# A reordered first stage, wider stores of q and k, and an output written by index in a transformer kernel of four layers

## The chip, the cores and the metric

The kernel runs on one core of one Trainium2 chip. The metric is the device time of one execution in microseconds, taken as the median of several executions.

## The reference

The input x holds 2 sequences of 1024 rows of 256 numbers, the context 2 x 77 rows of 256. Four layers follow each other; each takes the layer norm of x and adds its result to x. The first and third are cross attention to the context, the second contains a causal attention and a mixture of experts of its own, the fourth is a mixture of experts with one expert for each row.

```python
def ffn0(x):                       # g1, g2: gains of the RMS norms
    x = x + mha(rmsnorm(x, g1))    # 16 heads of 16, rotated q and k, causal
    return x + moe(rmsnorm(x, g2)) # 8 experts, the best two for each row
def ffn1(x):
    top1 = argmax(x @ Wg + bg)     # 8 experts, hidden size 1024
    h = relu(x @ W1[top1] + b1[top1])
    return h @ W2[top1] + b2[top1]
x = x + xattn0(layernorm(x), ctx)  # one head: softmax(q k'/16) v
x = x + ffn0(layernorm(x))
x = x + xattn1(layernorm(x), ctx)  # 16 heads
x = x + ffn1(layernorm(x))
```

## The kernel before

Everything is float32 except the parts of q and k described below. The 2048 rows lie in `X` as 16 tiles of 128; the first stage takes them in four chunks of 512. Each engine has its own program, written out by hand, and semaphores set the order between engines. Each DMA is issued by one engine's queue, in that queue's order: most by SP, those with indices by GpSimd.

**First stage (lines 1376 to 1455 on TensorE).** First the context's keys are multiplied into one small matrix `A0` and a row `CB0`, the values into `V0` (L1385 to L1397). For a chunk, DVE takes the mean and variance of the rows (`stats1`), GpSimd the reciprocal root (`rstd`), DVE the normalised rows `Z` (`normed1`). TensorE transposes them (L1405, `rows_T1`), and multiplies with `A0` for the scores of each tile (L1415) and with a row of ones for the bias (L1417, `scores1`). ScalarE makes the weights, TensorE transposes them (L1425, `weights_T1`) and multiplies with V (L1431, `heads1`). DVE adds that to `X` (L945, `add_heads`) and normalises a second time (L957 to L968, `normed2`, which writes `U` and, as plain rows, `H`). TensorE transposes `U` (L1405, copied by ScalarE in L762), and projects it to q, k (L1442, `project`) and the attention's values (L1450, `values`).

DVE multiplies q and k by the tables of the rotation (L936, `rope_part`), and GpSimd makes sums and differences of these (L612, L616). The result is split into three bf16 parts: ScalarE casts (`hi`, L747, and `mid`, L751), GpSimd subtracts (L618, L623). SP stores each part in four DMAs to `qk_dram` (L459, `send_parts`), so twelve a chunk, each with a slowest dimension of 4 on the DRAM side, and later loads them in another layout (L468, `load_qk`), for one step of stage two in six DMAs with 48, 32 and 16 leading rows for Q and for K.

**Second stage.** Causal attention in 8 steps (2 sequences x 4 groups of 4 heads) of three buffers. For a step TensorE makes score units for the maxima (L1482), DVE reduces them (L1003), and the row maxima, transposed, are copied in L1019 and sent by SP into the rows of Q behind its parts (L475, `load_max_rows`), so that TensorE's score product (L1497) subtracts them. ScalarE takes the exponential, TensorE the weighted sum (L1510). `clear()`, which fills the tables of the expert layers `xe_dram` and `xs_dram` with zeros, is issued by SP after the first chunk's parts.

**Last stage.** GpSimd scatters the normalised rows `H` by expert into `xs_dram` (L695), 16 DMAs of 128 rows of 1024 bytes. 23 tiles of 128 rows follow: SP loads one (L566) and sends one (L570), TensorE transposes (L1829), multiplies with W1 (L1841) and W2 (L1849), DVE evacuates with the bias added (L1356) into `YB5`, which SP stores in `ys_dram`. Loads and stores stand alternately in SP's program:

```python
for n in range(2):
    j = 2 * it + n
    sp.wait_ge(m5_xT, j + 1)
    load_tile(j + 2, n)
    send_tile(j, n)        # waits for the evacuation of tile j
```

At the end GpSimd gathers 16 tiles of 128 rows from `ys_dram` (L702), DVE adds them to `X` in four passes (L1374), and SP stores the output (L586).

## Time and profile before

| | |
|---|---|
| median of 3 runs | 1244.65 us (1239.31 to 1251.5) |
| the profiled execution | 1246.8 us, its span 1245.0 us |
| mean granted clock of TensorE | 0.812 of full speed |
| TensorE busy | 897.4 us (72%), its weight loads 616.2 us (49%) |
| DVE, ScalarE, GpSimd busy | 549.3, 316.5, 190.0 us (44, 25, 15%) |

The span goes from the first to the last instruction that the profiler saw; the 1.8 us between it and the time lie outside. Busy time is an average over stages with different limits, so stretches are looked at singly: the first stage, its border to the second, the second's eight steps, the tiles of the last, and what follows them.

### The profile page before, as it was taken

The numbers are of one execution on the slowest core, as the hardware profiler recorded it, in microseconds if no ns is written. First come the engines' busy times: TensorE is split into PE (matmuls) and PEld (weight loads), VectorE is DVE, ScalarE is ACT, GpSimd is POOL, SyncE is SP. The second block draws the span as 40 slices with busy tenths as digits, with TensorE's granted clock in tenths as the row PEclk, the third lists the DMA queues.
The fourth block names the chain that finished last, engine by engine and source line by source line (L and its number), as shares of the span: only waits on it lengthen the run. The fifth ranks groups of instructions, "written<-read, shape, count | busy, mean of one in ns | idle before, by whom it ended". The sixth has DMA issues, their size and how long they took to land. (4 is left out here: it accounts for less than half of the span.)

```text
span 1245.0 us, 15739 instructions
## 1 busy us (share of the span) xinstructions
PE 897.4 (72%) x5333; PEld 616.2 (49%) x5334; DVE 549.3 (44%) x1359; ACT 316.5 (25%) x431; POOL 190.0 (15%) x151
## 2 busy tenths in 40 slices
PE   4887771988598889864313994489889727999990
PEld 3555410333233343453202773267777627999980
DVE  2455580777576775234540110358454222333331
ACT  1122201444344445410000110133233103223310
POOL 0143604000000000000063002334010040000005
PEclk8576855999889999975556998689788557999995
DMA  5007651022302300360012343331000061111104
GB/s 174 1 19 219 124 125 53 1 52 53 53 1 52 53 2 15 89 279 1 0 57 92 127 137 95 110 97 34 1 1 1 1 224 36 37 38 34 34 27 138
DMA packets 60045, 83.59 MB, mean 67 GB/s; under 512 B 9687, under 2 KB 50012, under 8 KB 58201
## 3 DMA queue, kind: packets, MB, share of 16 engines
q1 hardware_dynamic: 52569, 69.26, 19.7%
q0 software_dynamic: 4608, 10.99, 2.9%
q10 hardware_dynamic: 2816, 2.62, 0.6%
q8 instruction: 36, 0.59, 0.2%
q14 instruction: 16, 0.13, 0.0%
HBM read 58.13 MB, written 25.95 MB: 68 GB/s over the span
## 5 line engine op out<-in xcount | busy, mean ns | idle before, releaser
L1003 DVE TENSOR_REDUCE REG<-PS 128x1 f32<-128x512 f32 (+3 forms) x304 | 189.9, 658 | 105.1 <-PE PS L1485 90.3
L780 ACT ACTIVATE REG<-PS 128x1024 f32<-128x1024 f32 (+1 forms) x192 | 145.5, 808 | 171.5 <-PE PS L1500 131.2
L1482 PE MATMUL PS<-XB,REG 96*128 96x512 bf16 (+3 forms) x384 | 120.3, 360 | 43.2 <-DVE REG L1003 28.5
L1497 PE MATMUL PS<-REG,XB 99*128 99x512 bf16 (+3 forms) x384 | 93.8, 335 | 29.1 <-DMA REG<-REG 28.5
L1482 PEld LDWEIGHTS PS<-XB,REG 96*128 96x128 bf16 x384 | 38.9, 101 | 133.3 <-DVE REG L1003 104.0
L1349 DVE TENSOR_SCALAR XF<-PS,XB 128x128 f32<-128x128 f32 x184 | 49.7, 343 | 98.6 <-PE PS L1841 98.6
L1841 PEld LDWEIGHTS PS<-XF,H 128*128 128x128 f32 x736 | 88.1, 197 | 2.8 <-issue 1.7
L1841 PE MATMUL PS<-XF,H 128*128 128x128 f32 x736 | 88.5, 280 | 1.1 <-ACT XF L872 1.1
L1849 PE MATMUL PS<-REG,XF 128*128 x368 | 84.8, 383 | 1.3 <-DVE XB L1356 0.9
L1510 PE MATMUL PS<-REG 128*32 128x512 f32 (+3 forms) x768 | 82.4, 502 | 0.0
L1849 PEld LDWEIGHTS PS<-REG,XF 128*128 128x128 f32 x368 | 68.0, 190 | 11.5 <-issue 1.9
L1497 PEld LDWEIGHTS PS<-REG,XB 99*128 99x128 bf16 x384 | 37.0, 100 | 64.6 <-issue 31.3
L1205 DVE TENSOR_SCALAR REG<-PS 128x1280 f32<-128x1280 f32 x8 | 11.9, 1491 | 104.0 <-PE PS L1674 104.0
L877 ACT ACTIVATE H<-REG 128x2048 f32 x23 | 43.9, 1910 | 49.4 <-DMA xs_dram<-H,XB 36.8
L1485 PE MATMUL PS<-CB 128*128 128x128 bf16 x256 | 54.5, 239 | 0.0
L1500 PE MATMUL PS<-CB 128*128 128x128 bf16 x256 | 50.4, 225 | 0.0
L662 POOL DMA_INDIRECT REG<-ye_dram,REG x32 | 33.0, 1032 | 109.1 <-DMA ye_dram<-REG 100.0
L1779 PEld LDWEIGHTS PS<-XB,XF 128*128 128x128 f32 x320 | 47.1, 218 | 4.8 <-issue 1.3
L1730 PE MATMUL PS<-XB,REG 128*128 128x308 f32 (+2 forms) x128 | 43.5, 489 | 6.7 <-DVE XB L1266 4.5
L1779 PE MATMUL PS<-XB,XF 128*128 128x34 f32 (+1 forms) x320 | 48.1, 296 | 0.0
L702 POOL DMA_INDIRECT H<-ys_dram,XB x16 | 16.8, 1049 | 190.3 <-DMA ys_dram<-XB 185.7
L1683 PE MATMUL PS<-REG 128*128 128x256 f32 (+1 forms) x192 | 44.6, 385 | 1.0 <-issue 1.0
(249 smaller groups left out, 1310.5 us busy)
## 6 DMA issues: line engine op xcount, KB each, us to landing
REG<-w_dram SPq DMA_DIRECT2D x16, 1024.0 KB, 11.7
qk_dram<-REG SPq DMA_DIRECT2D x48, 128.0 KB
REG<-w1e_dram SPq DMA_DIRECT2D x8, 512.0 KB, 3.6
...
XF<-xs_dram SPq DMA_DIRECT2D x23, 128.0 KB, 2.0
ys_dram<-XB SPq DMA_DIRECT2D x23, 128.0 KB, 1.7
```

What stands on the lines that cost most here:

```text
L780: nc.scalar.activation(PB[:, k % 2, 2 * pair:2 * pair + 2, q0:CW], s_ps[pair][:, :, q0:CW], ACT.Exp, scale=0.25).then_inc(s_sfree, 1)
L1003: last = nc.vector.reduce_max(MXP[:, h0:h0 + nh, i, int(not masked)], src, AX.X)
L1349: last = nc.vector.tensor_scalar(HT5[:, n, f, :], hT5_ps[n][:, f, :], B1C[:, ds(e * FC1 + f, 1)], 0.0, ALU.add, ALU.max)
L1482: last = nc.tensor.matmul(dst, QT[0:QROWS, n, h0 + h, i * P:(i + 1) * P], KT[0:QROWS, n, h0 + h, k0:k0 + w], start=True, stop=not masked)
L1485: last = nc.tensor.matmul(dst[:, w - P:w], identb, mask_q, start=False, stop=True)
L1497: last = nc.tensor.matmul(dst, KT[0:AROWS, n, hh, j * P:(j + 1) * P], QT[0:AROWS, n, hh, c * CW + q0:(c + 1) * CW], start=True, stop=not m ...
L1500: last = nc.tensor.matmul(dst[:, 0:P], identb, mask_k, start=False, stop=True)
L1510: last = nc.tensor.matmul(PS[VW * h:VW * (h + 1), 6, q0:CW], VS[:, n, j, h, :], PB[:, k % 2, h, q0:CW], start=(j == 0), stop=(j == CT * (c ...
L1683: last = nc.tensor.matmul(ye_ps[0:w, t, :], HTE[:, n, f, t * P:t * P + w], W2E[:, n, f, :], start=(f == 0), stop=(f == FC0 - 1))
L1779: last = nc.tensor.matmul(o4f_ps[:, h0 * HW:h1 * HW], PT4[:, j, :], VBD[:, c // CPB, j, 0:h1 - h0, :].rearrange("p h n -> p (h n)"), start ...
L1841: last = nc.tensor.matmul(hT5_ps[n][:, f, :], W1C[n][:, k, f * P:(f + 1) * P], XT5[:, n, k, :], start=(k == 0), stop=(k == KC - 1))
L1849: last = nc.tensor.matmul(y5_ps, HT5[:, n, f, :], W2S[:, ds(at, 1), f, :].squeeze(1), start=(f == 0), stop=(f == FC1 - 1))
```

## The change

The first stage becomes a pipeline over three chunks: while one chunk has its second normalisation and projection, the next one has its scores, and the one after that its first normalisation and transposes; the projection of k and the values of a chunk move behind the product with V of the next chunk. `project` is called with a row `r`, so that q's two halves lie before and after other work. The scores of a chunk get their bias by one product over all four tiles instead of one for each tile. ScalarE's queue loads the context's weights, and the first load of `X` is split.

`qk_dram` holds the groups of heads inside the rows, so that a store has 128 leading rows. Each part has a semaphore of its own for its stores. `load_qk` reads the same values with the slowest dimension of 8. `clear()` moves behind the first `load_max_rows`, and fills wider rows out of a buffer `FILL`.

`H` and `X` now lie side by side in `ROWS`, with eight copies of the row's number behind them; the scatter sends all 2080 bytes. In the last stage SP loads a tile's normalised rows and, separately, the rest (`XR5`: residual and number). DVE adds the bias to the residual ahead of the evacuation, the evacuation adds both, and GpSimd writes the 128 rows into the output by their numbers. Filler rows carry the bits of 1.0 as their number, which is above the last row's, and are skipped. The gathers, the last additions and `ys_dram` are gone.

```diff
...
-qk_dram = nc.dram_tensor("qk_dram", (2, NS, PARTS, 2, 32, S), bf16, kind="Internal").ap()
+qk_dram = nc.dram_tensor("qk_dram", (2, B, PARTS, 2, NG * 32, S), bf16, kind="Internal").ap()
...
-xs_dram = nc.dram_tensor("xs_dram", (SLOTS1, D), f32, kind="Internal").ap()
-ys_dram = nc.dram_tensor("ys_dram", (SLOTS1, D), f32, kind="Internal").ap()
...
-X = sb("X", [P, NT, D])
-H = sb("H", [P, NT, D])
+xs_dram = nc.dram_tensor("xs_dram", (SLOTS1, 2 * D + 8), f32, kind="Internal").ap()
+RW = 2 * D + 8
+ROWS = sb("ROWS", [P, NT, RW])
+H, X, IDS = ROWS[:, :, 0:D], ROWS[:, :, D:2 * D], ROWS[:, :, 2 * D:RW].bitcast(i32)
...
+    sp.dma_start(CB[:], const_b_in).then_inc(ld_one, 16)
+    sp.dma_start(KT[QROWS:AROWS].rearrange("p n h (a t) -> p (n h a) t", t=P),
+                 const_b_in[0:PARTS, 3 * P:4 * P].unsqueeze(1).to_broadcast([PARTS, BUFS * GH * S // P, P])).then_inc(ld_one, 16)
     def clear():
         sp.wait_ge(s_zero, 1)
...
+        for r0 in range(0, SLOTS0, 4 * P):
+            m = min(4, (SLOTS0 - r0) // P)
+            sp.dma_start(xe_dram[r0:r0 + m * P].rearrange("(a p) d -> p a d", p=P), FILL[:, 0:m, 0:D]).then_inc(s_fill, 16)
+        for r0 in range(0, SLOTS1, 4 * P):
+            m = min(4, (SLOTS1 - r0) // P)
+            sp.dma_start(xs_dram[r0:r0 + m * P].rearrange("(a p) d -> p a d", p=P), FILL[:, 0:m, :]).then_inc(s_fill, 16)
+        sp.dma_start(ye_dram[SLOTS0:SLOTS0 + 1], FILL[0:1, 0, 0:D]).then_inc(s_fill, 16)
...
     def send_parts(c):
...
                 for r in range(2):
                     at = n if a else PARTS - 1 - n
-                    sp.dma_start(qk_dram[a, b * NG:(b + 1) * NG, at, r, :, cc * CW:(cc + 1) * CW],
-                                 PARTB[:, n, a, r, :]).then_inc(s_qkst, 16)
+                    sp.dma_start(qk_dram[a, b, at, r, :, cc * CW:(cc + 1) * CW],
+                                 PARTB[:, n, a, r, :]).then_inc(s_st[n], 16)
...
     def load_qk(s, n):
+        b, g = s // NG, s % NG
...
         for run in RUNS:
             for a, buf, p0 in ((0, QT, PARTS - run), (1, KT, 0)):
...
-                             src[s, p0:p0 + run].rearrange("p r c -> (p r) c")).then_inc(ld_qk[n], 16)
+                src = qk_dram[a, b, p0:p0 + run, :, 32 * g:32 * (g + 1)].rearrange("p r (i h) t -> i (p r) (h t)", h=GH)
+                sp.dma_start(buf[row:row + run * HD, n].rearrange("p h t -> p (h t)"), src).then_inc(ld_qk[n], 16)
...
-    send_parts(0)
-    clear()
-    for c in range(1, CPB):
+    def parts_stored(chunks):
+        for n in range(PARTS):
+            sp.wait_ge(s_st[n], 16 * 4 * chunks)
+    for c in range(CPB):
         send_parts(c)
-    sp.wait_ge(s_qkst, 16 * 12 * CPB)
-    load_qk(0, 0)
-    sp.dma_start(KT[QROWS:AROWS].rearrange("p n h (a t) -> p (n h a) t", t=P),
-                 const_b_in[0:PARTS, 3 * P:4 * P].unsqueeze(1).to_broadcast([PARTS, BUFS * GH * S // P, P])).then_inc(ld_tab, 16)
-    for n in range(1, BUFS):
+    parts_stored(CPB)
+    for n in range(BUFS - 1):
         load_qk(n, n)
-    for c in range(CPB, NCH):
+    send_parts(CPB)
+    load_qk(BUFS - 1, BUFS - 1)
+    for c in range(CPB + 1, NCH):
         send_parts(c)
     load_max_rows(0, 0)
-    sp.wait_ge(s_qkst, 16 * 12 * NCH)
+    parts_stored(NCH)
+    clear()
...
-    def load_tile(j, n):
-        sp.dma_start(XS5[:, n], xs_dram[ds(j * P, P)]).then_inc(ld_xs[n], 16)
...
-    def send_tile(j, n):
-        sp.wait_ge(m5_ys, j + 1 + FIRST)
-        sp.dma_start(ys_dram[ds(j * P, P)], YB5[:, n]).then_inc(m5_out[n], 16)
...
-    for c in range(NCH):
-        sp.wait_ge(s_fin, c + 1)
-        sp.dma_start(out.rearrange("b (t p) d -> p (b t) d", p=P)[:, c * CT:(c + 1) * CT], X[:, c * CT:(c + 1) * CT, :]).then_inc(s_out, 16)
-    sp.wait_ge(s_out, 16 * NCH)
...
+    def load_z(j):
+        sp.dma_start(XS5[:, j % 2], xs_tiles[j, :, 0:D]).then_inc(ld_xs[j % 2], 16)
+    def load_residual(j):
+        sp.dma_start(XR5[:, j % 2], xs_tiles[j, :, D:RW]).then_inc(ld_xr5[j % 2], 16)
+    for j in range(2):
+        load_z(j)
+        load_residual(j)
+    for j in range(NT1 - 2):
+        sp.wait_ge(m5_xT, j + 1)
+        load_z(j + 2)
+        if j:
+            sp.wait_ge(s_outr[(j - 1) % 2], 16 * ((j - 1) // 2 + 1))
+            load_residual(j + 1)
+    j = NT1 - 3
+    sp.wait_ge(s_outr[j % 2], 16 * (j // 2 + 1))
+    load_residual(j + 2)
...
+    def rotate(c, a):
...
+        pool.wait_ge((s_rq, s_rt)[a], c + 1)
+        if c:
+            pool.wait_ge(s_lo, c)
+        nc.gpsimd.tensor_tensor(ROT[:, a, 0, :], RT[:, 0, a], RT[:, 1, a], ALU.subtract).then_inc(s_rot, 1)
+        nc.gpsimd.tensor_tensor(ROT[:, a, 1, :], RT[:, 2, a], RT[:, 3, a], ALU.add).then_inc(s_rot, 1)
...
+    def lo(c):
+        pool.wait_ge(s_mid, c + 1)
+        if c:
+            pool.wait_ge(s_st[2], 16 * 4 * c)
+        nc.gpsimd.tensor_tensor(part[:, 2], rotf, part[:, 1], ALU.subtract).then_inc(s_lo, 1)
...
-    for c in range(NCH + 1):
...
-        if c:
-            pool.wait_ge(s_rt, c)
-            if c > 1:
-                pool.wait_ge(s_lo, c - 1)
-            chain(nc.gpsimd.tensor_tensor(ROT[:, :, 0, :], RT[:, 0], RT[:, 1], ALU.subtract))
...
-            nc.gpsimd.tensor_tensor(ROT[:, :, 1, :], RT[:, 2], RT[:, 3], ALU.add).then_inc(s_rot, 1)
...
+    for c in range(NCH):
+        if c > 1:
+            lo(c - 2)
+        rstd2(c)
+        if c:
+            rotate(c - 1, 0)
+            rotate(c - 1, 1)
...
+        if s == BUFS:
+            chain(nc.gpsimd.memset(FILL, 0.0))
+            nc.gpsimd.memset(FILL[:, :, 2 * D:RW], 1.0).then_inc(s_zero, 1)
...
     for t in range(NT):
...
-                                     in_=H[:, t, :], in_offset=None, bounds_check=SLOTS1 - 1,
+                                     in_=ROWS[:, t, :], in_offset=None, bounds_check=SLOTS1 - 1,
                                      oob_is_err=True).then_inc(s_scat5, 16)
-    pool.wait_ge(s_scat5, 16 * NT)
-    pool.wait_ge(m5_out[0], 16 * ((NT1 + 1) // 2) + FIRST)
-    pool.wait_ge(m5_out[1], 16 * (NT1 // 2) + FIRST)
-    for t in range(NT):
-        nc.gpsimd.indirect_dma_start(out=H[:, t, :], out_offset=None, in_=ys_dram,
-                                     in_offset=bass.IndirectOffsetOnAxis(ap=IDX5[:, t:t + 1], axis=0),
-                                     bounds_check=SLOTS1 - 1, oob_is_err=True).then_inc(s_gat5[t // CT], 16)
+    out_rows = out.rearrange("b s d -> (b s) d")
+    for j in range(NT1):
+        n = j % 2
+        pool.wait_ge(m5_ys, j + 1 + FIRST)
+        nc.gpsimd.indirect_dma_start(out=out_rows, out_offset=bass.IndirectOffsetOnAxis(ap=XR5[:, n, D:D + 1].bitcast(u32), axis=0),
+                                     in_=YB5[:, n], in_offset=None, bounds_check=B * S - 1,
+                                     oob_is_err=False).then_inc(s_outr[n], 16)
...
 def _(act):
     for primed in (me_out, me_ys):
         act.sem_inc(primed, FIRST)
+    for a, b in ((ctxT, ctxT_in), (wk0, wk0_in), (bk0, bk0_in)):
+        act.dma_start(a, b).then_inc(ld_k, 16)
+    for a, b in ((wq0T, wq0T_in), (bq0, bq0_in), (wv0, wv0_in), (bv0, bv0_in.partition_broadcast(P))):
+        act.dma_start(a, b).then_inc(ld_w, 16)
+    act.wait_ge(ld_k, 16 * 3)
...
-        act.wait_ge(s_rot, c + 1)
...
-            act.wait_ge(s_qkst, 16 * 12 * c)
+        act.wait_ge(s_rot, 4 * (c + 1))
+        if c:
+            act.wait_ge(s_st[0], 16 * 4 * c)
...
     for c in range(NCH):
         if c:
             evac_v(c - 1)
-        if c + 1 < NCH:
...
         act.wait_ge(s_uT, c + 1)
...
+        if c + 2 < NCH:
+            evac_zT(c + 2)
+        if c + 1 < NCH:
...
-    act.wait_ge(s_lo, NCH)
-    act.wait_ge(s_qkst, 16 * 12 * NCH)
     act.sem_inc(s_sfree, 2)
...
-            dve.wait_ge(s_rot, c)
+            dve.wait_ge(s_rot, 4 * (c - 1) + 2 * a + 2)
...
     for c in range(NCH):
+        if c:
+            rope_part(c - 1, 0)
         add_heads(c)
+        if c:
+            rope_part(c - 1, 1)
...
         if c + 1 < NCH:
             maxima(c + 1)
...
-            stats1(c + 2)
-        rope_part(c, 0)
-        if c + 2 < NCH:
             normed1(c + 2)
-        rope_part(c, 1)
+        plain_rows(c)
...
-    dve.wait_ge(s_lo, NCH)
-    dve.wait_ge(s_qkst, 16 * 12 * NCH)
-    dve.wait_ge(s_fill, 16 * NFILL)
...
-    def evac_y5(j, n, it, e):
+    def residual_b2(n, it, e):
+        dve.wait_ge(ld_xr5[n], 16 * (it + 1))
+        chain(nc.vector.tensor_tensor(XR5[:, n, 0:D], XR5[:, n, 0:D], B2B[:, ds(e, 1), :].squeeze(1), ALU.add))
...
+    def evac_y5(j, n, it, first=False):
         dve.wait_ge(m5_y, j + 1 + FIRST)
-        dve.wait_ge(m5_out[n], 16 * it + FIRST)
-        nc.vector.tensor_tensor(YB5[:, n], y5_ps, B2B[:, ds(e, 1), :].squeeze(1), ALU.add).then_inc(m5_ys, 1)
+        if not first:
+            dve.wait_ge(s_outr[n], 16 * it)
+        nc.vector.tensor_tensor(YB5[:, n], y5_ps, XR5[:, n, 0:D], ALU.add).then_inc(m5_ys, 1)
...
-    for c in range(NCH):
-        dve.wait_ge(s_gat5[c], 16 * CT)
-        xc = X[:, c * CT:(c + 1) * CT, :]
-        nc.vector.tensor_tensor(xc, xc, H[:, c * CT:(c + 1) * CT, :], ALU.add).then_inc(s_fin, 1)
...
-    pe.wait_ge(ld_w, 16 * 7)
+    pe.wait_ge(ld_k, 16 * 3)
...
+    pe.wait_ge(ld_w, 16 * 4)
...
+        nc.tensor.matmul(sc_ps[:, :, 0:LK], ones_row, CB0[:, b * LK:(b + 1) * LK].unsqueeze(1).to_broadcast([1, CT, LK]),
+                         start=True, stop=False)
         for t in range(CT):
             for k in range(KC):
-                nc.tensor.matmul(sc_ps[:, t, 0:LK], ZT[:, k, t * P:(t + 1) * P], A0[:, k, b * LK:(b + 1) * LK],
-                                 start=(k == 0), stop=False)
-            last = nc.tensor.matmul(sc_ps[:, t, 0:LK], ones_row, CB0[:, b * LK:(b + 1) * LK], start=False, stop=True)
+                last = nc.tensor.matmul(sc_ps[:, t, 0:LK], ZT[:, k, t * P:(t + 1) * P], A0[:, k, b * LK:(b + 1) * LK],
+                                        start=False, stop=(t == CT - 1 and k == KC - 1))
...
     def heads1(c):
         pe.wait_ge(s_pTs, c + 1)
+        if c + 1 < NCH:
+            pe.wait_ge(s_zTs, c + 2)
...
-    def project(c, a):
-        pe.wait_ge(s_uTs, c + 1)
-        if a == 0 and c:
-            pe.wait_ge(s_vs, c)
-        for r in range(2):
-            for k in range(KC):
-                m = 2 * a + r
-                last = nc.tensor.matmul(qk_ps[:, a, r, :], wqk[:, k, m * P:(m + 1) * P], UT[:, k, :],
-                                        start=(k == 0), stop=(k == KC - 1))
-        last.then_inc((s_q, s_k)[a], 1)
+    def project(c, a, r):
...
+    pe.wait_ge(ld_c, 16)
...
-    rows_T1(Z, zT_ps, s_z, s_zT, 0)
     scores1(0)
+    rows_T1(Z, zT_ps, s_z, s_zT, 1)
     weights_T1(0)
...
     for c in range(NCH):
         heads1(c)
         if c:
+            for r in range(2):
+                project(c - 1, 1, r)
             values(c - 1)
-        if c + 1 < NCH:
-            pe.wait_ge(s_var2, c + 1)
-            rows_T1(Z, zT_ps, s_z, s_zT, c + 1)
-        if c:
             pe.wait_ge(s_rt, c)
         rows_T1(U, uT_ps, s_u, s_uT, c)
         if c + 1 < NCH:
             scores1(c + 1)
-        project(c, 0)
+        project(c, 0, 0)
+        if c + 2 < NCH:
+            pe.wait_ge(s_var2, c + 1)
+            rows_T1(Z, zT_ps, s_z, s_zT, c + 2)
         if c + 1 < NCH:
             weights_T1(c + 1)
-        project(c, 1)
+        project(c, 0, 1)
+    for r in range(2):
+        project(NCH - 1, 1, r)
     values(NCH - 1)
...
```

On TensorE, in the first stage, from one chunk's product with V to the next. Before, the products L1431, then the values of the chunk before (L1450), the transposes of `U` and of the next `Z` together (L1405), four tiles' scores (L1415) and biases (L1417), of which the first two stand here, q's projection (L1442), the weights' transposes (L1425), k's projection:

```order
L1431 MATMUL PS<-REG 128x256 x4
L1450 MATMUL PS<-REG 128x256 x8
L1405 MATMUL PS<-CF,REG 128x128 x16
L1415 MATMUL PS<-REG 128x77 x2
L1417 MATMUL PS<-REG,CF 128x77
...
L1442 MATMUL PS<-REG 128x512 x4
L1425 MATMUL PS<-CF,REG 77x128 x4
L1442 MATMUL PS<-REG 128x512 x4
```

After, with L1474 the products with V, L1485 projections, L1494 values, L1445 transposes, L1453 the bias, L1457 the scores, L1466 the weights' transposes:

```order
L1474 MATMUL PS<-REG 128x256 x4
L1485 MATMUL PS<-REG 128x512 x4
L1494 MATMUL PS<-REG 128x256 x8
L1445 MATMUL PS<-CF,REG 128x128 x8
L1453 MATMUL PS<-REG,CF 128x4x77
L1457 MATMUL PS<-REG 128x77 x8
L1485 MATMUL PS<-REG 128x512 x2
L1445 MATMUL PS<-CF,REG 128x128 x8
L1466 MATMUL PS<-CF,REG 77x128 x4
L1485 MATMUL PS<-REG 128x512 x2
```

k's projection and the values of the chunk before now stand between the products with V and the transposes of `U`; the transposes of the next-but-one chunk stand between the halves of q.

On SP, at the border of the stages. Before, the end of the third step's loads (L468), the third and the fourth chunk's parts (L459), the first and second row maxima (L475) and the next loads:

```order
L468 DMA XB<-qk_dram 16x4096
L459 DMA qk_dram<-REG 4x32x512 [waits p1_hi]
L459 DMA qk_dram<-REG 4x32x512 x3
L459 DMA qk_dram<-REG 4x32x512 [waits p1_mid]
...
L459 DMA qk_dram<-REG 4x32x512 [waits p1_lo]
L459 DMA qk_dram<-REG 4x32x512 x3
L475 DMA REG<-REG 3x32x128 [waits p2_maxT]
L475 DMA REG<-REG 3x32x128 [waits p2_maxT,p1_qkst]
L468 DMA REG<-qk_dram 48x4096 [waits p2_scoresT]
```

After, the end of the third step's loads (L472), the fourth chunk's parts (L462), the row maxima (L478) and the clearing writes (L448 to L452):

```order
L472 DMA XB<-qk_dram 16x1x4096
L462 DMA qk_dram<-REG 128x512 [waits p1_hi]
L462 DMA qk_dram<-REG 128x512 x3
...
L462 DMA qk_dram<-REG 128x512 [waits p1_lo]
L462 DMA qk_dram<-REG 128x512 x3
L478 DMA REG<-REG 3x32x128 [waits p2_maxT]
L448 DMA xe_dram<-REG 128x4x256 [waits p1_part2_stored,zeros_made,p1_part1_stored,p1_part0_stored]
L448 DMA xe_dram<-REG 128x4x256 x4
L451 DMA xs_dram<-REG 128x4x520 x5
L451 DMA xs_dram<-REG 128x3x520
L452 DMA ye_dram<-REG 1x256
L478 DMA REG<-REG 3x32x128 [waits p2_maxT]
```

The third step's loads moved between the third and the fourth chunk's parts, and twelve clearing writes stand between the first and the second step's row maxima.

## Rows read from the trace of the kernel before

**Rows 1.** Windows: stretch, length, busy (count) PE, PEld, DVE, ACT, POOL; clock; DMA; GB/s

```profile
1035.00:1212.00 177.00, 174.16 (x1148) 159.90 (x1147) 59.00 (x206) 50.15 (x44) 0.00 (x0) 0.99 0.10 32
1212.00:1245.00 33.00, 0.32 (x2) 0.00 (x0) 5.33 (x5) 0.00 (x0) 16.79 (x16) 0.58 0.43 131
```

**Rows 2.** Timeline, TensorE and ScalarE, first stage: start, busy, what, [idle before].

```profile
11.44 2.39 PE L1385 MATMUL PS<-REG 128*128 128x154 f32 x8 [11.44 <-DMA REG<-bv_dram]
...
31.95 3.75 PE L1431 MATMUL PS<-REG 77*128 77x256 f32 x8 [0.78 <-ACT REG L730]
...
51.19 6.41 PE L1442 MATMUL PS<-REG 128*128 128x512 f32 x8
57.88 3.60 PE L1442 MATMUL PS<-REG 128*128 128x512 f32 x8
61.31 1.89 PE L1431 MATMUL PS<-REG 77*128 77x256 f32 x8
...
73.32 1.94 PE L1405 MATMUL PS<-CF,REG 128*128 128x128 f32 x8 [4.20 <-DVE REG L964]
75.30 1.02 ACT L762 ACTIVATE REG<-PS 128x1024 f32<-128x1024 f32 x1 [5.11 <-PE PS L1405]
75.96 0.70 PE L1417 MATMUL PS<-REG,CF 1*128 1x77 f32 x2
76.59 1.13 PE L1415 MATMUL PS<-REG 128*128 128x77 f32 x4
...
126.07 1.89 PE L1431 MATMUL PS<-REG 77*128 77x256 f32 x8
...
150.22 3.62 PE L1450 MATMUL PS<-REG 128*128 128x256 f32 x16
```

**Rows 3.** Timeline, DVE, first stage; GpSimd's L616 runs beside it from 69.72 to 72.06.

```profile
57.71 2.48 DVE L936 TENSOR_TENSOR REG<-PS,REG 128x512 f32<-128x512 f32 x4 [3.73 <-PE PS L1442]
...
64.19 1.66 DVE L945 SCALAR_TENSOR_TENSOR X<-PS,SM,X 128x256 f32<-128x256 f32 x4
...
67.81 0.16 DVE L957 TENSOR_SCALAR SM<-MV 128x4 f32<-128x4 f32 x1
...
69.79 3.39 DVE L964 TENSOR_SCALAR REG<-X,MV,SM 128x256 f32<-128x256 f32 x4 [1.82 <-POOL SM L600]
...
73.10 1.37 DVE L968 TENSOR_SCALAR H<-X,MV,SM 128x256 f32<-128x256 f32 x4
```

**Rows 4.** Timeline, the border of the first and second stages.

```profile
183.53 0.22 DVE L1019 COPY REG<-PS 96x128 bf16<-96x128 bf16 x1 [0.50 <-PE PS L1525]
...
188.03 1.91 ACT L747 ACTIVATE REG<-REG 128x2048 bf16<-128x2048 f32 x1 [32.94 <-DMA qk_dram<-REG]
...
211.48 0.58 PE L1497 MATMUL PS<-REG,XB 99*128 99x512 bf16 x1 [27.99 <-DMA REG<-REG]
...
249.54 0.75 SPq L475 DMA_DIRECT2D REG<-REG  x1
```

**Rows 5.** Windows of 4 us, with the columns of the first group.

```profile
112.00:116.00 4.00, 4.00 (x15) 3.31 (x15) 0.00 (x0) 0.28 (x1) 3.64 (x1) 0.50 1.04 340
132.00:136.00 4.00, 0.00 (x0) 0.00 (x0) 2.10 (x8) 0.67 (x3) 3.14 (x2) 0.90 0.27 89
164.00:168.00 4.00, 3.63 (x13) 1.19 (x12) 3.57 (x7) 0.00 (x0) 0.00 (x0) 0.50 0.99 184
```

**Rows 6.** Waits from 1035 to 1212 (total, times, longest); DMA issues (KB, us to land).

```profile
PEld PS L1829 <- DMA XF<-xs_dram: 3.0, 11, 0.4
...
XF<-xs_dram SPq DMA_DIRECT2D x23, 128.0 KB, 2.0
...
xs_dram<-H,XB POOLq DMA_INDIRECT x16, 2.8
```

**Rows 7.** Timeline, the scatter's last issue and the last evacuation.

```profile
1028.82 0.98 POOL L695 DMA_INDIRECT xs_dram<-H,XB  x1 [0.30 <-issue]
...
1212.48 0.42 DVE L1356 TENSOR_TENSOR XB<-PS,XB 128x256 f32<-128x256 f32 x1 [4.15 <-PE PS L1849]
```

147 lines of the change are left out of this document (77 added, 70 removed).

## The prediction

> **What bounds the kernel now.** I read the windows of the stages first, then the order of time inside the first stage, at its border to the second, and at the end. The last stage is TensorE's own time (busy 174.16 of 177 us, at full clock), and the change takes no product out of it. After it come 33 us in which TensorE does nothing and GpSimd is busy for 16.79 [rows 1]: the gathers, the addition and the output. In the first stage four chunks follow each other. The products with V begin at 31.95, 61.31 and, in the last chunk, 126.07, and the last matmul stage ends at 150.22 + 3.62 = 153.84 [rows 2]: 31.4 us a chunk, then 27.8. It is a chain through all engines, and part of it runs at half clock: the same eight projection matmuls take 6.41 us at 1.2 GHz and 3.60 us at 2.4 GHz [rows 2]. At the border to the second stage TensorE waits 27.99 us, until 211.48, for the DMA of the row maxima; DVE had them ready at 183.75. ScalarE meanwhile waited 32.94 us for stored parts before it could cast the last chunk's first part [rows 4]. So the max rows wait on SP behind the last chunk's parts, these behind the casts, and those behind the stores of the chunk before.
>
> **The change, part by part.** The sum is made against the profiled execution: span 1245.0, time 1246.8 us, which is 2.2 above the median 1244.65.
>
> *Start.* The context's products begin at 11.44, when the last weight has landed [rows 2]. Now ScalarE's queue loads these weights beside SP's, and the first product waits for three of seven. I estimate 6 to 7 us for its start, so 5 gained. A tile's scores take 1.70 us (0.63 for the bias pair, from 75.96 to 76.59, and about 1.07 for the four products, whose row of 1.13 reaches into the next pair [rows 2]). With one bias product a chunk of about 0.7 us this is 4 x 1.07 + 0.7 = 5.0 instead of 6.8: 1.8 gained. Against this, the second chunk's transposes (1.94 [rows 2]) and what is left of its normalisation now precede the first product with V: 2.6 lost. **Sum: 4 gained.**
>
> *Chunks.* The chain from one product with V to the next, with the rows' durations: heads 1.9, residual and statistics on DVE 3.8 (64.19 to 67.97), k's rotation products 2.5, second normalisation 2.0 (it takes 3.39 where GpSimd runs beside it and about 1.4 alone [rows 3]), U's transposes 1.9, scores 5.0, half of q's projection 3.2, the next-but-one chunk's transposes 1.9, the weights' transposes 1.0 (half of the eight), q's other half 3.2: 26.4 us [rows 2, 3]. While DVE works for its 8.3 us, TensorE has k's projection and the values of the chunk before (3.60 + 3.62 at full clock), which formerly stood elsewhere; that is where TensorE's idle time goes, and next late is TensorE itself. 31.4 - 26.4 = 5.0, three times: **15 gained.** After the last heads product: 1.9 + 3.8 + 2.5 + 2.0 + 1.9 + 1.0 for the copy of U + 3 x 3.6 = 23.9 with q at full clock, 26.7 with q at half; I take 25.8 against 27.8: **2 gained.** If the clock stays full in the sparse parts too (0.9 less for U's transposes, 2.4 for scores, 2.8 for q, 0.9 and 0.5 for the other transposes), a chunk's chain is 18.9, though GpSimd's long passes can hold DVE as the 3.39 shows; so the stage gains at most some 37. If all of it ran at half clock, TensorE's own work would be 3.75 + 4 x 3.2 + 7.2 + 2 x 1.9 + 5.0 + 1.0 = 33.6 a chunk, and nothing would be gained. I stay near the mixed case, since dense projections turn fast after 6.41 us and values run at full clock [rows 2]. The first stage: **21 gained, bounds 8 and 37.** Two waits are new: heads waits until the following chunk's transposes are copied (behind it stand all of TensorE's products; the copy comes before the weights' copy that heads waits for anyway, so nothing), and GpSimd's third part waits for its own stores of a chunk earlier (long landed).
>
> *Border to stage two.* Parts go out as 128 leading rows instead of 4. While they are stored now, 0.27 of the 16 engines are busy at 89 GB/s; loads of Q and K use 0.99 at 184 GB/s and other clearing writes 1.04 at 340 [rows 5]. On all engines twelve stores take about 5 us instead of 18. The last chunk's casts no longer wait for all twelve stores of the chunk before, and only two steps' loads, not three, stand ahead of the parts of that chunk before. From the end of the first stage the first row maxima take 183.75 - 153.84 = 30 us; the last parts need rotation, two casts and two subtractions, 15 to 17 us, so SP is at the max rows before DVE. What remains is one DMA's latency: about 4 of the 28 us, **24 gained.** ScalarE and GpSimd no longer wait for the stores either, but TensorE's start was later than theirs, so nothing more. If loads or stores are slow in the queue, up to 10 of the 24 stay. The clearing writes are moved behind the first max rows, and they grow to 8.7 MB: at 340 GB/s 26 us. SP issues the second step's max rows only after them. Their cover is the first step: before, 249.54 - 211.48 = 38 us lay between the two [rows 4]. Cost 0; without that cover, the rest of 26.
>
> *Last stage.* SP now loads a tile's rows without waiting for the product of the tile before: 11 waits of 3.0 us in all go [rows 6], **2 gained.** DVE has one more addition of 128x256 (0.42 [rows 7]) in each tile of 7.7 us (177 / 23 [rows 1]), ahead of the evacuation and while TensorE works: 0. The scattered rows double to 2080 B. GpSimd's 16 issues of 0.98 us [rows 7] set that stretch, not the bytes; I take **1 lost**, bounds 0 and 16 (each issue twice as long).
>
> *End.* The last evacuation ends at 1212.90, so 32.1 us remain to 1245.0 [rows 7]. Now they hold one indirect write, 0.98 + 2.8 us [rows 6, 7], and SP's closing wait, estimated at 1.8: 5.6. **26.5 gained**, bounds 24 and 28. Gathers, additions and the output's DMAs, all in this tail, go.
>
> Sum: 21 + 24 + 2 - 1 + 26.5 = 72.5; 1246.8 - 72.5 = **1174**.
>
> **The rivals.** *Full clock through the first stage*: for it speaks that TensorE's gaps almost vanish, against it that scores are sparse and never ran fast here; 37 instead of 21 gives 1158.
>
> *Loads at half rate.* They now have 8 leading rows where they had 48, 32 and 16. If the leading rows set the engines, as 4 rows did with 0.27, half of the engines load, and 1.57 MB take 17 us instead of 8.5 (184 GB/s [rows 5]). In the steps that is hidden in some 37 us; at the border two steps' loads stand ahead of the parts on SP, and 17 us more would leave 10 of the wait: 1184. Against it: 16 engines at 184 GB/s carry 11.5 each, the four at 89 carry 20, so eight may well reach the same total. The Trainium skill, DMA: Bandwidth & Descriptors, section "Why a DMA increments its semaphore by 16 and not by 1", says that a DMA uses the largest number of engines up to 16 that divides the slowest dimension of both sides: four for the stores, with which the 0.27 agrees, and sixteen after; but eight for the new loads. By that rule alone, with the rate per engine as it is, the sum would be 1184; with the rate that the four reach, 1174.
>
> *DVE and GpSimd hold the first stage*: GpSimd's four short passes and its two long ones lie beside the normalisations, each of which may lose 2 us or more as with the 3.39 [rows 3]; 10 instead of 21 gives 1185.
>
> *Longer scatter*: twice the time for each of 16 issues, 1190.
>
> *Slower than before*: SP waits for tile j-1's output write before it loads tile j+2's and later rows. After a product the write should be done in 0.42 + 0.98 + 2.8 = 4.2 us, the next load 2.4 later (2.0 to land [rows 6] and an estimated 0.4 to issue), and the rows are needed after one and a half tiles, 11.5 us: slack 4.9. A write longer than 9.1 us costs its excess in each of some 21 tiles; from 12.5 us on the whole gain is gone, and at 13.5 us the time is 1174 + 21 x 4.4 = 1266. Against it: the scatter's writes by the same queue land in 2.8.
>
> **How the numbers follow.** Forecast 1174: 0.45. Full clock 0.15, loads at half rate 0.15, DVE and GpSimd 0.13, longer scatter 0.09, slower 0.03. The range runs from the full-clock case, 1157, to two of the late cases together, 1174 + 10 + 13 = 1197. About 1% is what a measurement of this kernel can tell from no change; only the last rival lies above: faster 0.96, within 0.01, slower 0.03.
>
> **What would show it.** In the profile after: scores about 5 us a chunk or less, products with V 24 to 28 us apart, the last of the first stage at about 133; DMA share near 1 while parts are stored; TensorE's wait for the max rows 3 to 6 us; no waits on rows in the last stage; the end 5 to 6 us after the last evacuation. It is wrong if the max rows still wait for the queue, if chunks stay at 30 us, or if output writes hold the tiles.

## The result and the profile after

The changed kernel takes 1171.1 us (median of 4 runs, 1164.79 to 1174.37) against 1246.9 us for the kernel before, a ratio of 0.939 (95% interval 0.935 to 0.943). Ratios are taken from fast runs alone, and a slow run (1626.34 us at a granted clock of 0.542), one of ten of the experiment with the loads ahead of the stores, is left out there and of its median. The forecast was 1174. Its profiled execution has a span of 1172.5 and a time of 1174.4 us, 72.4 less than that of before. The program falls into eight stretches, cut at events that both traces have:

| stretch | before, us | after, us | gained | forecast |
|---|---|---|---|---|
| start to the first product with V | 31.95 | 28.25 | 3.7 | 4 |
| three chunks, to the last product with V | 94.12 | 78.51 | 15.6 | 15 |
| from there to the end of the last values | 27.77 | 29.94 | -2.2 | 2 |
| to the first score product of stage two | 57.64 | 31.62 | 26.0 | 24 |
| to the first issue of the last scatter | 797.96 | 796.86 | 1.1 | 0 |
| to the first transpose of a tile | 23.87 | 24.27 | -0.4 | -1 |
| to the end of the last evacuation | 179.59 | 172.60 | 7.0 | 2 |
| to the end of the span | 32.1 | 10.5 | 21.6 | 26.5 |

The sum agrees with the forecast to 0.1 us, though three of its terms missed by 4 to 5 us each: they cancel, which is luck. The fifth stretch shows how far single executions differ: it is nearly the same work in every kernel here and takes 787 to 803 us in the fourteen profiled executions, and 9.6 us less than in the changed kernel where only the store of the last tile differs.

Last products, and what follows them, in windows of the changed kernel; the columns are those of [rows 1]:

```profile
989.00:1162.00 173.00, 170.17 (x1150) 159.43 (x1150) 67.08 (x230) 52.03 (x46) 21.59 (x22) 0.98 0.16 47
1162.00:1172.50 10.50, 0.00 (x0) 0.00 (x0) 0.06 (x1) 0.00 (x0) 0.98 (x1) 0.70 0.00 0
```

TensorE counts as busy for 98% of the tiles, as before, though for nearly the same products it is now 170.17 us and was 174.16 [rows 1]. GpSimd's 16.79 us of the tail have become 0.98. But 10.5 us are left in which hardly anything but this last write's issue is busy.

The first stage, TensorE, from the third product with V to the end (L1474 products with V, L1485 projections, L1494 values, L1445 transposes, L1453 and L1457 bias and scores):

```profile
80.19 1.89 PE L1474 MATMUL PS<-REG 77*128 77x256 f32 x8
81.92 3.60 PE L1485 MATMUL PS<-REG 128*128 128x512 f32 x8
85.36 3.62 PE L1494 MATMUL PS<-REG 128*128 128x256 f32 x16
94.01 1.94 PE L1445 MATMUL PS<-CF,REG 128*128 128x128 f32 x8 [5.03 <-DVE REG L992]
95.87 1.39 PE L1453 MATMUL PS<-REG,CF 1*128 1x308 f32 x2
97.19 3.70 PE L1457 MATMUL PS<-REG 128*128 128x77 f32 x16
100.69 3.70 PE L1485 MATMUL PS<-REG 128*128 128x512 f32 x4
104.39 0.82 PE L1466 MATMUL PS<-CF,REG 128*77 128x128 f32 x4
105.05 1.88 PE L1485 MATMUL PS<-REG 128*128 128x512 f32 x4
106.76 1.89 PE L1474 MATMUL PS<-REG 77*128 77x256 f32 x8
...
123.64 9.60 PE L1485 MATMUL PS<-REG 128*128 128x512 f32 x16 [1.11 <-ACT REG L789]
133.08 3.62 PE L1494 MATMUL PS<-REG 128*128 128x256 f32 x16
```

This chunk takes 26.6 us, and the three take 26.2 on average, 31.4 before [rows 2]. A wait of 5.03 us for the second norm is left, and behind it the transposes, the scores and the first half of q run slower: that half takes 3.70 us, the other 1.88. The window over that stretch, with the columns of [rows 1]:

```profile
94.00:104.00 10.00, 9.99 (x30) 6.63 (x30) 3.04 (x6) 3.82 (x9) 4.06 (x1) 0.50 0.16 52
```

TensorE is busy throughout, and the granted clock is 0.50, its lower level of 1.2 GHz.

The same chunk on DVE (L964 k's rotation products, L992 the second norm):

```profile
86.86 2.47 DVE L964 TENSOR_TENSOR REG<-PS,REG 128x512 f32<-128x512 f32 x4
89.26 4.61 DVE L992 TENSOR_SCALAR REG<-ROWS,MV,SM 128x256 f32<-128x256 f32 x4
```

And on GpSimd (L612 and L613 the rotations):

```profile
87.03 1.64 POOL L603 TENSOR_TENSOR SM<-SM,CF 128x8 f32<-128x8 f32 x1 [1.33 <-DVE SM L985]
88.64 1.27 POOL L612 TENSOR_TENSOR REG<-REG 128x512 f32<-128x512 f32 x1
89.87 1.31 POOL L613 TENSOR_TENSOR REG<-REG 128x512 f32<-128x512 f32 x1
91.14 1.31 POOL L612 TENSOR_TENSOR REG<-REG 128x512 f32<-128x512 f32 x1
92.41 1.30 POOL L613 TENSOR_TENSOR REG<-REG 128x512 f32<-128x512 f32 x1
```

The norm takes 4.61 us with four rotations beside it, where before it took 3.39 with one long one beside it, and a like pass 1.37 alone [rows 3]. In the first chunk, where no rotation runs, it takes 1.38.

At the border of the stages, the copy of the row maxima on DVE and the first score product on TensorE:

```profile
165.12 0.22 DVE L1054 COPY REG<-PS 96x128 bf16<-96x128 bf16 x1 [0.49 <-PE PS L1574]
...
168.32 0.59 PE L1546 MATMUL PS<-REG,XB 99*128 99x512 bf16 x1 [3.23 <-DMA REG<-REG]
```

And SP's queue (L478 row maxima, L448 to L452 clearing writes):

```profile
165.37 0.84 SPq L478 DMA_DIRECT2D REG<-REG  x1
166.41 4.72 SPq L448 DMA_DIRECT2D xe_dram<-REG  x5
171.17 11.02 SPq L451 DMA_DIRECT2D xs_dram<-REG  x6
182.24 1.19 SPq L452 DMA_DIRECT2D ye_dram<-REG  x1
207.08 0.78 SPq L478 DMA_DIRECT2D REG<-REG  x1
```

The wait is 3.23 us instead of 27.99 [rows 4]; SP is at the maxima as they appear. The second step's maxima go out at 207.08, 38.8 us after the first score product (38.1 before), 24 us after the last clearing write was issued: the cover holds. The last chunk's twelve stores go out from 142.67 to 154.67, as their parts become ready, so SP is free 10.7 us before the maxima are.

Loads of Q and K, and a stretch with stores of parts, in windows with the columns of [rows 1]:

```profile
120.00:124.00 4.00, 2.30 (x9) 1.93 (x10) 1.74 (x5) 1.43 (x2) 0.29 (x1) 0.50 0.51 186
144.00:148.00 4.00, 3.45 (x12) 0.94 (x11) 3.39 (x7) 1.19 (x1) 2.78 (x1) 0.50 0.67 242
```

The loads with 8 leading rows carry 186 GB/s at a mean engine share of 0.51, where it was 184 at 0.99 before [rows 5]: for the same busy time of the engines, twice as much. By the Trainium skill, DMA: Bandwidth & Descriptors, section "Why a DMA increments its semaphore by 16 and not by 1", eight leading rows go to eight engines, and the share of 0.51 agrees.

The end of the program, evacuation (DVE) and indirect write (GpSimd) of the last tile:

```profile
1161.63 0.42 DVE L1392 TENSOR_TENSOR XB<-PS,XF 128x256 f32<-128x256 f32 x1 [3.29 <-PE PS L1898]
1162.85 0.98 POOL L723 DMA_INDIRECT out_dram<-XB,XF  x1 [3.52 <-DVE XB L1392]
```

Among the DMA issues, the last number is the us to landing:

```profile
out_dram<-XB,XF POOLq DMA_INDIRECT x23, 2.4
```

The writes land about 2.4 us after their issue, and the last two move no rows at all (0.00 MB from 1155 us on), since with this input their tiles hold only filler. Yet the span ends at 1172.5, 8.7 us after the instruction's end. In the trace's records an instruction named DRAIN, which is not counted as busy, stands at the end of GpSimd's program, from 1162.63 to 1172.32; SP, which waits for the landing, is through at 1165.17.

### The profile page after: what moved, and what is told of

Read it like the earlier page. It is cut to its first block and busy times, and to the rows that moved or that the text cites. A ratio compares the mean times of both kernels' runs of the same rounds, so it can differ in the third digit from the quotient of the medians.

```text
span 1172.5 us, 15649 instructions
## 1 busy us (share of the span) xinstructions
PE 886.2 (76%) x5309; PEld 608.3 (52%) x5310; DVE 554.4 (47%) x1378; ACT 316.4 (27%) x431; POOL 198.6 (17%) x168
## 5 line engine op out<-in xcount | busy, mean ns | idle before, releaser
L1890 PEld LDWEIGHTS PS<-XF,ROWS 128*128 128x128 f32 x736 | 88.0, 196 | 2.8 <-issue 1.7
L1890 PE MATMUL PS<-XF,ROWS 128*128 128x128 f32 x736 | 88.4, 280 | 1.1 <-ACT XF L900 1.1
L1546 PEld LDWEIGHTS PS<-REG,XB 99*128 99x128 bf16 x384 | 37.5, 101 | 40.7 <-ACT REG L810 13.7
L905 ACT ACTIVATE ROWS<-REG 128x2048 f32 x23 | 44.0, 1911 | 49.6 <-DMA xs_dram<-ROWS,XB 37.0
L723 POOL DMA_INDIRECT out_dram<-XB,XF x23 | 22.6, 981 | 155.7 <-DVE XB L1392 155.7
```

Source lines behind the costliest of these rows:

```text
L1546: last = nc.tensor.matmul(dst, KT[0:AROWS, n, hh, j * P:(j + 1) * P], QT[0:AROWS, n, hh, c * CW + q0:(c + 1) * CW], start=True, stop=not m ...
L1890: last = nc.tensor.matmul(hT5_ps[n][:, f, :], W1C[n][:, k, f * P:(f + 1) * P], XT5[:, n, k, :], start=(k == 0), stop=(k == KC - 1))
```

## Experiments

The diffs are shortened to what matters. Unless it is said otherwise, each kernel is the changed one with the edit shown.

**The old layout of the parts.**

```diff
-qk_dram (2, B, PARTS, 2, NG * 32, S); stores 128x512; loads 8 x (p r) x 4096
+qk_dram (2, NS, PARTS, 2, 32, S);     stores 4x32x512; loads 48, 32, 16 x 4096
```

> The changed kernel with the table of q and k parts laid out as before (stores with 4 leading rows, loads with 48, 32 and 16), everything else as changed. Theory: at the border the leading rows of the stores are what counts, so most of the 26 us that the border gave comes back: the last chunk's first part is cast some 15 us later than in the changed kernel, the wait of TensorE for the first row maxima grows from 3.2 us to 15 to 25 us, and the kernel takes 1185 to 1195 us. Rival: the order on SP (clearing writes moved away, two steps' loads ahead instead of three, a semaphore for each part) did it; then the wait stays under 8 us and the time within 5 us of the changed kernel.

1192.7 us (ratio to before 0.959, 0.955 to 0.964). The first score product in its timeline:

```profile
184.30 0.59 PE L1546 MATMUL PS<-REG,XB 99*128 99x512 bf16 x1 [15.82 <-DMA REG<-REG]
```

Among its waits from 130 to 200 us (total, times, longest), ScalarE's for stores:

```profile
ACT REG L773 <- DMA qk_dram<-REG: 10.0, 1, 10.0
```

The first stage ends at 137.0, as in the changed kernel; the border then takes 47.3 us instead of 31.6. The last chunk's twelve stores stand on SP for 20.9 us (from 156.25), 12.0 in the changed kernel. So the layout, of stores and loads together, is 15.7 of the 26 gained there, and 10.3 come from elsewhere in the change. ScalarE's cast of the last chunk waits for stores again, but 10.0 us and not 32.9.

**The clearing writes back in the first stage.**

```diff
-parts_stored(NCH); clear()
+send_parts(0); clear()     # FILL in XF, filled at the start
```

> The changed kernel with the clearing writes back behind the first chunk's parts, from a block of the rows' buffer for stage two, which is filled at the start; all else as changed. Theory: of the 26 us that the border gave, the layout of the parts is 15.7, and the rest is the order of loads and parts on SP and the parts' own semaphores; the clearing writes, now some 25 us of transfers in the first stage, delay the second chunk's parts, but these are awaited only with the loads at 115 us; so the first scores come within 3 us of the changed kernel's 168.3. Rival: the moved clearing writes are the other 10 us of the border; then TensorE's wait for the first row maxima goes from 3.2 us to 8 us or more.

1169.0 us (0.939, 0.934 to 0.943). The wait for the first row maxima is the changed kernel's:

```profile
169.66 0.58 PE L1547 MATMUL PS<-REG,XB 99*128 99x512 bf16 x1 [3.22 <-DMA REG<-REG]
```

The border takes 31.6 us from the end of the first stage (138.1). With the new layout the place of the clearing writes costs nothing here; with the old one it was not tried. The other 10.3 us are then probably among the order of loads and parts on SP and the semaphores for each part; these were not taken apart.

**The last stage of before.**

```diff
-in_=ROWS[:, t, :]; load_z, load_residual; residual_b2; indirect write for each tile
+in_=H[:, t, :];    load_tile, send_tile; gathers, additions and output at the end
```

> The changed kernel with the last stage of before: rows of 1024 bytes scattered, stores of the tiles on SP, gathers, additions and output at the end; X and H apart again. Theory: the last stage is independent of the rest, so the tile loop (172.6 us from the first transpose to the last evacuation) goes back to 179.6 and the end after the last evacuation from 10.4 to 32.1 us, the scatter gives 0.4 back: 28.3 us more than the changed kernel, 1196 to 1203 us, and the first stage ends as in the changed kernel within 1 us. Rival: the rows' larger stride or the added DMAs cost something in the stages before; then the first stage or the middle gets shorter by over 2 us and the sum is under 1195 us.

1199.0 us (0.960, 0.951 to 0.969). The first stage ends at 136.9; the tiles take 179.9 us (989.45 to 1169.36), and 32.1 us follow. The last stage is worth what the table says, and the wider rows cost the other stages nothing that can be seen.

**The loads ahead of the stores, in the kernel before.**

```diff
 sp.wait_ge(m5_xT, j + 1)
 load_tile(j + 2, j % 2)
-send_tile(j, j % 2)
+if j: send_tile(j - 1, (j - 1) % 2)
```

> The kernel before with one edit: in the last stage SP issues the store of tile j - 1, not of tile j, behind the load of tile j + 2, so that no load stands behind an evacuation that is still to come. Theory: the 7.0 us that the change gained in the tile loop, where the named waits were 3.0 us, all come from late loads: a late load also keeps TensorE from loading the next weights during the last products; then the loop takes 172 to 174 us here instead of 179.6, and the kernel 1237 to 1241 us. Rival: only the named 3.0 us were the loads, the rest came from the stores and loads of the rows sharing the memory; then the loop stays at 176 us or more.

SP's loop is also written out, as in the change. 1236.8 us (0.994, 0.990 to 0.998). One period of its loop on TensorE, from one tile's transposes (L1826) to the next one's (L1846 second product, L1838 first product of the next tile):

```profile
1105.89 0.38 PE L1826 MATMUL PS<-CF,XF 128*128 128x128 f32 x2
1106.11 3.62 PE L1846 MATMUL PS<-REG,XF 128*128 x16
1109.57 3.73 PE L1838 MATMUL PS<-XF,H 128*128 128x128 f32 x32
1113.14 0.38 PE L1826 MATMUL PS<-CF,XF 128*128 128x128 f32 x2
```

A tile takes 7.25 us and the loop 172.5 (1029.12 to 1201.61), the gain of the change to 0.1 us. So the order of loads and stores was the 7.0 us, though the waits named 3.0 [rows 6]; what the branches of SP's loop had in it was not separated. Most of it had stood in TensorE's busy time: the loop's 1150 products count as 175.6 us busy before, 169.9 here and 170.2 in the changed kernel.

**The last tile without GpSimd.** The last of 23 tiles goes to a table that nobody reads, so rows that it holds would be missing in the output; with this input it holds only filler.

```diff
-for j in range(NT1):         # indirect writes
+for j in range(NT1 - 1):
+sp.dma_start(last_dram, YB5[:, (NT1 - 1) % 2])
```

> The changed kernel, but the last of the 23 tiles is stored by SP into a spare table in place of the indirect write by GpSimd, so rows that this tile holds are missing in the output. Theory: after GpSimd's last indirect write the program's end waits for GpSimd itself, about 8.5 us after that instruction's end, however early the data has landed; with tile 22 the last (its issue ends 4.5 us earlier) the end comes 4 to 5 us earlier after the last evacuation: about 6 us instead of 10.4. Rival: the 10.4 us are the landing of the last output write and a fixed close of the program, on whatever queue; then the end stays 9.5 to 11 us after the last evacuation.

1163.7 us (0.938, 0.931 to 0.945; not to be told from the changed kernel by time alone). The last indirect write on GpSimd:

```profile
1149.69 0.98 POOL L728 DMA_INDIRECT out_dram<-XB,XF  x1 [6.05 <-DVE XB L1397]
```

The last evacuation on DVE:

```profile
1152.97 0.42 DVE L1397 TENSOR_TENSOR XB<-PS,XF 128x256 f32<-128x256 f32 x1 [3.29 <-PE PS L1903]
```

And the span, by core:

```profile
core 0: 1159.3 us, clock 0.837
```

The end comes 5.9 us after the last evacuation, and 8.6 us after the end of GpSimd's last indirect write (1150.67), as it came 8.7 after it in the changed kernel and 8.1 in the kernel before (1235.84 + 1.01 to 1245.0). GpSimd's DRAIN ends at 1159.07 here and SP's wait for its last store at 1155.09; in the kernel before the DRAIN ends at 1244.77, 1.5 us after SP. The span follows GpSimd, not the data.

**GpSimd's rotations behind the second norm.**

```diff
 if c:
+    pool.wait_ge(s_u, c + 1)
     rotate(c - 1, 0)
```

> The changed kernel with one more wait: GpSimd begins a chunk's four rotation passes only when DVE has written the next chunk's second norm. Theory: the norm's four passes take 4.61 us instead of 1.4 because GpSimd's rotations run beside them; apart, they take 1.4 to 2.0 us, the U transposes start 2.5 to 3 us earlier in each of three chunks, and the first stage ends 4 to 8 us earlier (some of it may return as GpSimd's chain, which then runs later). Rival: the long passes are DVE's own reads of the rows, whose stride grew with the new layout of the rows; then they stay above 4 us and GpSimd's later start lengthens the stage by 0 to 5 us.

1160.7 us (0.934, 0.928 to 0.939; the interval touches that of the changed kernel, so the gain is read from the traces). The second chunk's norm on DVE:

```profile
63.23 1.37 DVE L993 TENSOR_SCALAR REG<-ROWS,MV,SM 128x256 f32<-128x256 f32 x4
```

TensorE behind it, the third chunk's scores, and q and k of the last chunk:

```profile
64.74 1.06 PE L1446 MATMUL PS<-CF,REG 128*128 128x128 f32 x8 [1.73 <-DVE REG L993]
...
66.45 2.01 PE L1458 MATMUL PS<-REG 128*128 128x77 f32 x16
68.29 1.93 PE L1486 MATMUL PS<-REG 128*128 128x512 f32 x4
76.00 1.94 PE L1446 MATMUL PS<-CF,REG 128*128 128x128 f32 x8 [5.78 <-DVE REG L949]
...
92.90 3.70 PE L1458 MATMUL PS<-REG 128*128 128x77 f32 x16
...
114.78 7.13 PE L1486 MATMUL PS<-REG 128*128 128x512 f32 x16 [1.11 <-ACT REG L790]
```

4.61 us become 1.37, so it was GpSimd beside it and not the rows' stride. The first stage ends at 125.4, 11.3 earlier, more than the 4 to 8 expected. In the second chunk TensorE is at full clock behind the shorter wait (half of q in 1.93 us), but most of the gain returns: the first norm of a later chunk (L949) now runs beside GpSimd, takes 5.21 us, and TensorE waits 5.78 for it; the chunk gains 1.1 us. The third gains 5.2, though its scores take 3.70 us again, and the last stretch 6.5, with q and k in 7.13 us instead of 9.60. The Trainium skill, SBUF — State Buffer, section "Who interferes with whom", names an exclusive lock on a port pair that DVE shares with GpSimd, which tensor_scalar among others can take; the trace agrees in that only the tensor_scalar passes are long, while the rotation products (L964 in the changed kernel), which read PSUM, take 2.47 us beside GpSimd.

**Idle products in TensorE's wait**, ten (eight in the first chunk), then five (six). Their results are read by nobody.

```diff
 values(c - 1)
+for k in range(10 if c else 8):     # second kernel: 5 and 6
+    nc.tensor.matmul(PS[:, 3, :], ZT[:, k % KC, 0:P], ZT[:, k % KC, :], start=True, stop=True)
 rows_T1(U, uT_ps, s_u, s_uT, c)
```

> The changed kernel with idle products: 8 or 10 float32 products of 128 x 512 whose result nobody reads, put into TensorE's wait for the second norm of each chunk. Theory: TensorE falls to half clock in that wait of 5 to 7 us and stays there for the U transposes, the scores and the first half of q (1.94, 5.1 and 3.70 us a chunk); kept busy, it runs these at full clock, about 1.0, 2.8 and 1.9 us, and the chunk gets 3 to 5 us shorter, the first stage 10 to 16. Rival: the scores wait on DVE and ScalarE anyway, so that the chunk gains less than 1.5 us; or the clock falls regardless, and nothing changes or the idle products cost up to 2 us a chunk.

> The changed kernel with idle products again, but 5 and 6 instead of 10 and 8, since each took 0.87 us, not 0.45, and ten of them outlasted the wait of 5 us by 3.7. Theory: the U transposes, scores and first half of q of a chunk run at full clock (1.04, 2.8 and 1.9 us as with ten) without being pushed back, so the first stage ends 6 to 12 us earlier than in the changed kernel. Rival: the chunk is held by DVE's maxima and ScalarE's exponentials as soon as the scores are fast, and TensorE only waits later, for the weights; then the first stage gains less than 4 us.

With ten, 1175.4 us (0.943, 0.939 to 0.948) and the first stage ends at 142.6: ten took 8.75 us and not 4.5, a mistake in their size. With five, 1163.2 us (0.934, 0.927 to 0.940, which overlaps the changed kernel's interval). Its third chunk (L1512 the idle products):

```profile
85.95 4.46 PE L1512 MATMUL PS<-REG 128*128 128x512 f32 x10
91.16 1.07 PE L1445 MATMUL PS<-CF,REG 128*128 128x128 f32 x8 [0.75 <-DVE REG L992]
92.16 0.78 PE L1453 MATMUL PS<-REG,CF 1*128 1x308 f32 x2
92.88 2.01 PE L1457 MATMUL PS<-REG 128*128 128x77 f32 x16
94.72 1.93 PE L1485 MATMUL PS<-REG 128*128 128x512 f32 x4
100.67 0.67 PE L1466 MATMUL PS<-CF,REG 128*77 128x128 f32 x4 [4.03 <-ACT REG L750]
```

And the window over the stretch behind the idle products:

```profile
92.00:100.00 8.00, 4.64 (x25) 2.76 (x22) 5.04 (x5) 3.53 (x7) 4.06 (x1) 1.00 0.20 66
```

The granted clock is 1.00 (2.4 GHz), and transposes, scores and half of q take 5.5 us from 91.16, where the changed kernel takes 10.4 from 94.01; then TensorE waits 4.03 for the exponentials. These had waited for a small pass of DVE (L955, 128x4 numbers), which took 3.82 us beside a subtraction of GpSimd of 4.06, and 0.17 in the changed kernel's first chunk: GpSimd holds DVE here too. The first stage ends at 131.2, 5.5 us earlier, between what the two theories gave.

**Further on the same way.** Both norms ahead of the rotations, the third part's subtraction on DVE, ScalarE's cast of the first part behind its copies; then one line exchanged; then with idle products, and these also with the one wait alone.

```diff
-rotate, then rstd(c + 2); maxima, then normed1(c + 2); lo() on GpSimd
+rstd(c + 2), wait for s_z, rotate; normed1(c + 2), then maxima; lo() on DVE
...
-lo(NCH - 2); rope_part(NCH - 1, a)
+rope_part(NCH - 1, a); lo(NCH - 2)    # second kernel
+2 (6) idle products                   # third; fourth: with the one wait alone
```

> The kernel with GpSimd's rotations behind the second norm, and further: they also wait for the first norm of the chunk after, whose statistics and norm DVE takes ahead of the maxima; the third part's subtraction goes to DVE for all chunks but the last, and ScalarE's casts stand behind its copies for the chunk. Theory: in that kernel the one long wait left on TensorE (5.8 us for the transposes' rows, whose norm takes 5.2 us beside GpSimd's subtraction) goes, as do ScalarE's casts ahead of the exponentials (4 us once); chunks come about 21 us apart, and the first stage ends 3 to 8 us earlier than there. Rival: GpSimd's rotations, now later, hold the next chunk's products on DVE (they wait for the rotation tables' buffers) or the last parts; then it gains nothing.

> The kernel with both norms ahead of GpSimd's rotations, with one edit: the third part's subtraction for the third chunk stands behind the last chunk's rotation products on DVE, no longer ahead of them, where it waited 9.2 us for ScalarE's cast and held the last values back. Theory: the last stretch falls from 39.5 us to 23 to 26, the first stage ends at 118 to 122 us after the start of the program instead of 136.7 in the changed kernel, and the time is 1152 to 1160 us. Rival: the last parts, which then come through DVE and GpSimd later, hold the first row maxima at the border, so that half or more of the 14 us returns there.

> The same kernel as the one with the rotation products first, with two idle products (six in the first chunk) in the wait for the second norm. Theory: in the chunks where the wait was about 2 us TensorE fell to half clock behind it in part; kept busy, it runs scores and q of each chunk at full clock and the first stage ends 3 to 7 us earlier than without. Rival: the wait that is left is DVE's, so that faster scores only wait longer for the next norm; then under 2 us.

> The changed kernel with GpSimd's rotations behind the second norm (one wait more) and two idle products (six in the first chunk) in TensorE's wait for that norm. Theory: both together take the first stage's end to 122 to 126 us, at most 3 us better than the wait alone (125.4), since what is left there is the wait for the first norm of the chunk after next and for ScalarE. Rival: the two gains add up (11.3 and 5.5 us): 120 us or less.

| kernel | time, us | ratio to before | first stage ends | first score product |
|---|---|---|---|---|
| changed | 1171.1 | 0.939 (0.935 to 0.943) | 136.7 | 168.3 |
| rotations behind the second norm | 1160.7 | 0.934 (0.928 to 0.939) | 125.4 | 159.4 |
| both norms first | 1166.9 | 0.935 (0.928 to 0.943) | 134.4 | 166.2 |
| and rotation products first | 1159.3 | 0.930 (0.926 to 0.934) | 123.6 | 160.0 |
| and idle products | 1159.0 | 0.929 (0.925 to 0.933) | 116.0 | 155.0 |
| one wait and idle products | 1159.3 | 0.932 (0.927 to 0.936) | 123.5 | 156.3 |

The kernel with both norms first missed its forecast: its later chunks are 20 to 22 us apart, but DVE then stood 9.2 us at a subtraction ahead of the last rotation products. With the lines exchanged, the last stretch takes 29.0 us, not the 23 to 26 expected, the stage ends at 123.6, not by 122, and the border 36.4 instead of 31.6: part of the 13 us is given back there, as the rival said, though not half. In the kernel with idle products as well the border takes 39.1. Two of its waits there, from 112 to 165 us:

```profile
ACT REG L766 <- DMA qk_dram<-REG: 14.6, 1, 14.6
...
PE PS L1537 <- DMA XB<-qk_dram: 5.3, 1, 5.3
```

The idle products brought the stage's end 7.6 us forward here, a little more than the 3 to 7 expected, and with the one wait alone 1.9. In that kernel, however, the first product with V came 1.8 us later (31.25); counted from there the gain is 3.6, just above the 3 expected at most. In the fifth kernel of the table, whose first stage ends 20.7 us before the changed kernel's, the first loads of Q and K and the stores of parts are late next. Its interval (0.925 to 0.933) lies below the changed kernel's, and so does that of the one without idle products (0.926 to 0.934): both are faster than the changed kernel and the one before. Among the last three rows of the table, times do not tell which is best.

## Why the prediction was right, and which steps were not

The time came out as forecast because the two large gains, the border and the end, have the mechanism that was forecast, and because the misses cancel.

**Start**: right, 3.7 of 4; the context's products start at 7.38, which gives 4.1 of the 5 us, and the rest cost 0.4 for 0.8. **Border**: right in mechanism and nearly in size (26.0 for 24): TensorE's wait is 3.2 us of the forecast 3 to 6, which is 24.8 less, the clearing writes stayed covered, and the loads at half the engine share reached the old rate, against the rival of half rate. The old layout showed that the new one is 15.7 of it; the rest is argued, not shown. That the share of the engines while parts are stored would come near 1 was wrong: 0.67, since the twelve stores come as their parts do, over 12 us and not 5.

**Chunks**: 15.6 of 15, but as a sum of two errors. "Second normalisation 2.0" was mis-sized: it takes 4.61, and q's rotation products stand ahead of the residual by another 1 us, so that in the second and third chunk the way from a product with V to the transposes of U is 13.7 and 13.8 us and not 10.2. In the first, with no rotations yet, it is 10.8. On the other side TensorE's part behind it is shorter than in the sum: 13.7 in the first two chunks against 16.2, as the second half of q and part of the later transposes run at full clock (1.88 us for 3.2), and 12.7 in the third, which has no later chunk to transpose, as the sum overlooked. Both rivals of this stage, GpSimd holding DVE and the clock, were in part true at once, and each was shown by an experiment: without the first the stage ends 11.3 us earlier (a part of this by the clock), with the clock kept up 5.5.

**Last stretch**: wrong, 2.2 lost for 2 gained. The step that failed is the same way to the transposes (13.8 us for 10.2, of which the norm is 2.6), with nothing here to balance it: q and k of the last chunk take 9.60 us, partly at half clock, as was assumed.

**Tile loop**: mis-sized, 7.0 for 2. The forecast took the 3.0 us of named waits and read the 174.16 us of busy time as the products' own; about 5.5 us of late loads were in it (175.6 against 170.2 and 169.9 over the whole loop), and removing these in the kernel before gave the whole 7.0.

**End**: mis-sized, 21.6 for 26.5 and below the bound of 24. "SP's closing wait, estimated at 1.8" was not the last thing: the program ends 8.7 us after GpSimd's last indirect write. The kernel before had the same end of GpSimd's program, 8.1 us, but there the last additions and the output ran meanwhile, and only the 1.7 us that SP waited at the close could be seen.

**Scatter** cost 0.4 for 1: the issues stand 0.98 us each as before, though a block of 128 rows now lands in 5.7 us and not 2.8. **Slower than before**, by output writes that hold the tiles: no such wait; they land in 2.4 us, as argued.
